# Second attention of a decoder layer: the maxima of a head pair placed behind the products of the pair before, and the next batch's token statistics placed inside the loop

**Profiler page.** The page is one execution under the profiler, slowest core; times in us unless marked ns, Lnnn a source line. Parts: engine busy times, 40 slices in busy tenths (PEclk is TensorE's granted clock), DMA queues, the critical chain, the costliest instruction groups (busy, mean ns, idle before and its releaser), DMA issues.

```text
span 1207.0 us, 19483 instructions
## 1 busy us (share of the span) xinstructions
PE 1119.0 (93%) x7089; PEld 780.4 (65%) x7105; DVE 850.8 (70%) x1980; ACT 636.2 (53%) x1535; POOL 365.8 (30%) x443
## 2 busy tenths in 40 slices
PE   3289999999999999999999999999998899999997
PEld 2156676767677666767676766677675566666665
DVE  4778878886888788788868887887887433334333
ACT  1464667486747856683867477556845322121221
POOL 0643245244414532451345055323523200000000
PEclk9789999999999999999999999999999899999999
DMA  7030100010001001000100020010012000000000
GB/s 261 12 95 10 40 10 1 10 40 10 1 10 49 1 5 45 10 1 10 40 9 2 10 49 1 1 40 1 1 71 75 1 0 1 18 1 18 1 18 18
DMA packets 14777, 30.05 MB, mean 25 GB/s; under 512 B 4762, under 2 KB 8602, under 8 KB 13082
## 3 DMA queue, kind: packets, MB, share of 16 engines
q1 hardware_dynamic: 14682, 28.80, 7.8%
HBM read 25.03 MB, written 3.77 MB: 24 GB/s over the span
## 4 chain that ended last, share of the span: by engine, by line
PE 67%; DVE 14%; POOL 10%; issue 5%; ACT 2%; SPq 1%; DMA 1%; another core or an unknown queue 0%; POOLq 0%; DVEq 0%; ACTq 0%
PE psO L363 9%; PE psO L514 8%; PE psT L496 8%; PE psS L712 7%; PE psO L737 7%; PE psO L530 6%; PE psS L610 5%; POOL q_r L1418 4%; POOL ee L1441 4%; PE psO L523 4%; PE psS L465 2%; PE psS L435 2%; DVE g L904 2%; POOL pn L1441 2%; DVE ee L982 2%
## 5 line engine op out<-in xcount | busy, mean ns | idle before, releaser
L1441 POOL TENSOR_TENSOR ee<-ee,rec 128x512 f32<-128x512 f32 (+1 forms) x256 | 236.1, 933 | 192.3 <-DVE rec L986 192.3
L496 PE MATMUL psT<-ident,ee 128*128 128x128 f32 x896 | 121.4, 275 | 22.2 <-POOL ee L1441 17.5
L496 PEld LDWEIGHTS psT<-ident,ee 128*128 128x128 f32 x896 | 102.0, 141 | 60.2 <-POOL ee L1441 34.9
L1287 ACT ACTIVATE ee<-psS,sbias,q_r 128x130 f32<-128x130 f32 (+1 forms) x256 | 128.6, 526 | 20.9 <-DVE sbias L886 20.9
L1397 ACT ACTIVATE g<-psS,inb 128x512 f32<-128x512 f32 x64 | 43.9, 687 | 168.7 <-DVE g L1137 157.0
L514 PE MATMUL psO<-pt,v 128*64 128x256 f32 (+1 forms) x1024 | 125.1, 365 | 0.0
L898 DVE COPY pt<-psT 128x512 f32<-128x512 f32 (+1 forms) x128 | 78.6, 614 | 60.6 <-PE psT L496 59.1
L712 PE MATMUL psS<-g,w_a 128*128 128x512 f32 x256 | 117.4, 602 | 0.8 <-ACT g L1387 0.8
L737 PE MATMUL psO<-w_b,g 128*128 128x256 f32 x512 | 115.6, 379 | 0.0
L982 DVE CUSTOM_DVE_ANT_0 ee<-ee,g 128x256 f32<-128x256 f32 x256 | 106.1, 469 | 5.9 <-ACT ee L1327 5.9
L737 PEld LDWEIGHTS psO<-w_b,g 128*128 128x128 f32 x512 | 97.3, 190 | 16.1
(11 more groups left out here) (185 smaller groups left out, 2181.5 us busy)
## 6 DMA issues: line engine op xcount, KB each, us to landing
w_b<-lr_d SPq DMA_DIRECT2D x24, 192.0 KB
inb<-in_x SPq DMA_DIRECT2D x8, 256.0 KB, 2.7
inb<-in_x_t SPq DMA_DIRECT2D x8, 256.0 KB, 2.6
inb<-in_box_i SPq DMA_DIRECT2D x8, 256.0 KB, 3.5
inb<-in_ctx_t SPq DMA_DIRECT2D x8, 256.0 KB, 2.9
w_a<-in_w_in SPq DMA_DIRECT2D x1, 2048.0 KB, 8.7
w_b<-in_w SPq DMA_DIRECT2D x1, 2048.0 KB, 9.1
out<-g SPq DMA_DIRECT2D x16, 128.0 KB, 1.8
```

The lines of the kernel that those rows point to most:

```text
L496: mm = nc.tensor.transpose(psT[:, hh, lo:lo + P], src, ident[:, :])
L1287: nc.scalar.activation(ee[:, s % 3, t, hh, 0:n], psS[:, 2 * (s % 2) + hh, lo:lo + n], ACT.Exp, bias=sbias[:, s, j:j + 1], scale=q_r[:, t, ...
L1441: return nc.gpsimd.tensor_tensor(dst, ee[:, i % 3, t, :, lo:lo + n], rec[:, i, 2 * t:2 * t + 2].unsqueeze(2).broadcast_to([P, 2, n]), ALU. ...
```

**Old kernel.**

| | before |
|---|---|
| time, median of 3 (lowest to highest) | 1208.81 us (1208.32 to 1209.27) |
| time of the profiled execution | 1208.81 us |
| its span | 1207.0 us |
| TensorE matmul busy | 1119.0 us, 93% |
| VectorE busy | 850.8 us, 70% |
| ScalarE busy | 636.2 us, 53% |
| GpSimd busy | 365.8 us, 30% |
| granted TensorE clock, mean | 0.984 |

**Task.**

```python
def attn(x, gamma, Wq, Wkv, q_scale, k_scale, null_kv, Wout):   # 16 heads of 64, one shared k, v
    ...
    attn = jax.nn.softmax(sim, axis=-1)
    ...
def xattn(queries, keys, values, boxes, Wq, bq, Wk, bk, Wv, bv, Wo, bo, Wg, bg):
    emb = box_relational_embedding(boxes)
    g = jax.nn.relu(jnp.einsum('bnmd,hd->bhnm', emb, Wg) + bg[None, :, None, None])
    q = (queries @ Wq.T + bq).reshape(b, nq, H, D_K).transpose(0, 2, 1, 3)
    k = (keys @ Wk.T + bk).reshape(b, nk, H, D_K).transpose(0, 2, 1, 3)
    v = (values @ Wv.T + bv).reshape(b, nk, H, D_V).transpose(0, 2, 1, 3)
    a = jnp.einsum('bhqd,bhkd->bhqk', q, k) / jnp.sqrt(jnp.float32(D_K))
    mn = jax.nn.softmax(jnp.log(jnp.clip(g, 1e-06, None)) + a, axis=-1)
    out = jnp.einsum('bhqk,bhkd->bqhd', mn, v).reshape(b, nq, H * D_V)
    return out @ Wo.T + bo
...
```

**Change tried.** In the second attention's loop on VectorE, step s took the maxima of pair s first and then the products, row sums and reciprocal of pair s-1. It now does the latter first. The statistics and the normalisation of the next batch's tokens, which stood between the last relational blocks ahead of the loop, now stand at the ends of steps 0 and 1 of it. The instructions themselves are the same, and no other engine's list is changed.

```diff
--- before.py
+++ after.py
@@ -956,22 +956,11 @@
                     for half in range(2):
                         relational(n, half)
                 then(nc.vector.tensor_tensor(x1[:, :, :], x1[:, :, :], bo[:, :].unsqueeze(1).broadcast_to([P, NT, D]), ALU.add))
-                if not last:
-                    token_statistics(b, then)
-                for half in range(2):
-                    relational(6, half)
-                if not last:
-                    tokens(b)
-                for half in range(2):
-                    relational(7, half)
+                for n in (6, 7):
+                    for half in range(2):
+                        relational(n, half)
 
                 for s in range(STEPS):
-                    i = CH + s
-                    if s < CH:
-                        dve.wait_ge(s_sc, b * NPAIR + i + 1)
-                        four = psS[:, 2 * (i % 2):2 * (i % 2) + 2, :].rearrange("p h (t s) -> p t h s", t=NT)
-                        nc.vector.tensor_reduce(nmx[:, i, :].rearrange("p (t h) -> p t h", t=NT), four, AX.X, ALU.max,
-                                                negate=True).then_inc(s_bias, 1)
                     if 1 <= s <= CH:
                         i = CH + s - 1
                         dve.wait_ge(s_exp, b * 4 * NPAIR + 4 * (i + 1))
@@ -984,9 +973,19 @@
                                     psum_e[:, i, 2 * t + hh:2 * t + hh + 1]))
                         then(*steps)
                         nc.vector.reciprocal(rec[:, i, :], psum_e[:, i, :]).then_inc(s_rec, 1)
+                    i = CH + s
+                    if s < CH:
+                        dve.wait_ge(s_sc, b * NPAIR + i + 1)
+                        four = psS[:, 2 * (i % 2):2 * (i % 2) + 2, :].rearrange("p h (t s) -> p t h s", t=NT)
+                        nc.vector.tensor_reduce(nmx[:, i, :].rearrange("p (t h) -> p t h", t=NT), four, AX.X, ALU.max,
+                                                negate=True).then_inc(s_bias, 1)
                     if 2 <= s < CH + 2:
                         take_probs(CH + s - 2, 4 * P)
                     if not last:
+                        if s == 0:
+                            token_statistics(b, then)
+                        if s == 1:
+                            tokens(b)
                         if s == 4:
                             key_norms(b, then)
                         if s == 6:
```

**Estimate beforehand.** The prediction took TensorE, nearly gapless in the second attention, as the bound: transposes of pair 2 come 2.2 us later, plus 0.3, so 8 x 2.5 = 20 us, giving 1229 us, between 1215 and 1237.

**Effect.** Slower: a run takes 1.3% more time than it did.

| | before | after |
|---|---|---|
| time, median (lowest to highest) | 1209.04 us (1208.32 to 1209.33) | 1224.5 us (1223.12 to 1225.69) |
| ratio | | 1.0129, 95% interval 1.0111 to 1.0146 |
| span of the profiled execution | 1207.0 us | 1224.2 us |
| one batch (2nd to 5th, by the first exponentials of the second attention) | 111.46 us | 113.55 us |
| last batch, from those to the first transpose of the feed-forward | 44.77 us | 47.39 us |

The kernel is slower by 15.5 us of the medians. The two profiled executions differ by 17.2 us, as that of the changed kernel took 1226.01 us, a little above its median. The rows account for the 17.2 us: seven batches of 113.55 - 111.46 = 2.09 us and 47.39 - 44.77 = 2.6 us in the last.

What follows compares the result with a forecast made beforehand.

Steps and rivals of the forecast that it cites:

- That the maxima ran beside the exponentials of the pair before: Second attention, before the change: VectorE takes the maxima of pair s while ScalarE runs the exponentials of pair s-1.
- The loop's length: Second attention: one turn is maxima 1.23, exponentials 1.57, products up to the reciprocal 1.49, hand-overs about 0.15: 4.45 us.
- Where it reaches TensorE: TensorE's transposes of pair 2 wait for ScalarE's copy of pair 1, behind pair 3's exponentials: 2.2 us later.
- The allowance of 0.3 us: Added in each batch to the 2.2 us delay, for the token work and ScalarE's own queue.
- The later pairs: From pair 4 on TensorE's own step, about 4.9 us, sets the pace; the loss neither grows nor is won back.
- the loop holds on: Last batch: less TensorE work between, so the loop holds longer; loss taken as the same or a little more.
- That taking the token work out ahead of the loop shortens nothing: VectorE's token work stood before a wait for TensorE, so removing it there shortens nothing.
- The gain that was named: Reciprocal and GpSimd's scaling up to 1.2 us earlier, products not meeting GpSimd; could close TensorE's 0.41 us gap.
- The strongest way to the other side: Earlier scaling closes TensorE's gaps (0.4 to 0.5 us a batch), slower exponentials hide in its queue: 1204 us; faster 0.05.

**Why the time grew, and which steps of the forecast held.**

**The main cause.** In the kernel before, VectorE took the row maxima of head pair s ahead of the products and the reciprocal of pair s-1. The change put them behind, and the products wait for ScalarE's exponentials of pair s-1, which wait for the maxima of pair s-1. Maxima, exponentials and products became one loop through two engines with one turn for every pair, where in the old order the maxima of pair s stood behind the products of pair s-2, so that a turn covered two pairs. Each pair now starts 4.43 us after the one before, while TensorE went from the scores of pair 1 to those of pair 5 in 3.9 us a step in the mean in the kernel before (355.96 to 371.47 us, with one gap of 0.41 us). TensorE, 93% busy before and the engine that sets the end, got gaps of 0.68, 0.86 and 1.06 us ahead of its transposes of pairs 0, 1 and 2 in each of seven batches. Three measurements carry this. With the loop order changed alone, the kernel took 1225.23 us, the same as the 1224.5 us of the whole change. With the new order and products over half of the keys, which shortens a product by 0.13 us, the turn shrank to 3.90 us and the time to 1210.5 us: 1.55 us less a batch, which is three turns' worth. And with ScalarE's copies of the transposed probabilities, which TensorE's next transposes wait for, moved ahead of the exponentials, the changed kernel took 1208.68 us. That is 15.8 us less, where the same edit takes only 4.1 us off the kernel before (1207.93 to 1203.84 us): so most of the loss reaches TensorE through these copies.

**That the maxima ran beside the exponentials of the pair before: not what the rows show.** The forecast said that, before the change, VectorE takes the maxima of pair s while ScalarE runs the exponentials of pair s-1. In the kernel before, the exponentials of pair 0 run from 355.74 to 357.31 us and the maxima of pair 1 start at 357.14, those of pair 1 from 358.40 to 359.97 and the maxima of pair 2 start at 360.13. The maxima of pairs 1 to 4 started when TensorE's scores were there, and overlapped the exponentials by 0.17 us at most. What the old order spared them was the wait for the products of pair s-1. The forecast's sum of a turn does not use that overlap, so it holds without it.

**The loop's length: right.** The forecast put one turn, of maxima, exponentials, products and hand-overs, at 4.45 us (its terms add up to 4.44). The trace shows 4.43 us for pair after pair.

**Where it reaches TensorE: right in the place.** The forecast said that ScalarE's copy of pair 1 stands behind the exponentials of pair 3, and that TensorE's transposes of pair 2 wait for it, 2.2 us later than before. They start 15.80 us after the first exponentials against 13.70 before, 2.10 us later, and 0.1 us after the copy ends. The delay is spread over three gaps, of which the forecast named only the last. And this way carries only part of it: with the copies ahead of the exponentials in both kernels the change still costs 0.60 us a batch (111.39 against 110.79 us), against 2.09 us with the copies behind (113.55 against 111.46 us). Once the copies no longer hold TensorE, GpSimd's scaling does, with 0.62 us ahead of pair 2. Whether the moved token work has a part in the 0.60 us was not tried.

**The allowance of 0.3 us: the term that was off.** The forecast added 0.3 us a batch for the token work and for ScalarE's queue, and so came to 8 x 2.5 = 20 us. With the token work left at its old place a batch took 113.53 us, with it moved 113.55: it costs nothing there, since it lies in the time for which VectorE waits for the exponentials (the normalisation ends at 365.82 us, the products behind it start at 365.97). The copy of pair 1, ScalarE's queue included, ended 15.70 us after the first exponentials, where the forecast without its allowance had 15.9. Seven batches lost 2.09 us each and the last 2.6, 17.2 us in the profiled executions and 15.5 us in the medians; the forecast of 1229 us was 4.5 us too high, inside its range. The change is clear of the noise: the interval of the ratio is 1.0111 to 1.0146, and the forecast had 0.91 on slower.

**The later pairs: right.** The loss was said neither to grow nor to be won back from pair 4 on. The transposes of pair 7 start 401.52 - 359.95 = 41.57 us after the first exponentials, against 395.24 - 355.74 = 39.50 before, 2.07 us later, much as those of pair 2 are (2.10). With the new order in steps 5 to 10 alone a batch grew by 0.24 us only. In the last batch, where TensorE has little between the transposes, the loop holds on, as forecast: its gaps ahead of them are 8.13 us in all, against 5.22 us before, and it is longer by 2.6 us.

**That taking the token work out ahead of the loop shortens nothing: right.** With the new loop order its place made no difference (1225.23 us at the old place, 1224.5 us at the new). With the old loop order the token work moved alone made the kernel slower by 1.8 us (1210.01 against 1208.24 us). There the maxima of pair 2 stand on the way to TensorE, and the normalisation ahead of them pushed them back by 1.09 us, of which 0.41 us a batch was left, as the first product behind them no longer met GpSimd's scaling. The two parts of the change do not add up: the waits that one makes hide the other.

**The gain that was named: real, and worth nothing.** The products do not meet GpSimd's scaling any more: they take 422 ns each instead of 469, and VectorE is busy 831 us instead of 851. Its waits for the exponentials meanwhile grew from 5.9 to 49.6 us. The reciprocal of pair 0 did come earlier, 3.10 us after the first exponentials instead of 4.03, that of pair 1 only by 0.16 us, and that of pair 2 later by 0.62 us. The strongest way to the other side, that the earlier reciprocal closes TensorE's small gaps before the loop delays anything, did not come: a gap of 0.68 us opens already ahead of the transposes of pair 0. By the order of ScalarE's list and its rows, they wait for a buffer that ScalarE finishes reading at 366.66 us, behind the exponentials of pair 1; that wait was not tried by itself.

**What to carry to other kernels.**

When two pieces of work of one engine change places, ask of the one that moves back what it now stands behind, and whether that waits for something which the moved piece itself feeds on another engine. If so, a loop through two engines arises; add up one turn of it from the rows and compare it with the step of the engine that sets the end, stretch by stretch: here a turn of 4.43 us cost 2.09 us a batch with early steps of 3.9 us in the mean, and 0.24 us where only the steps of 4.87 us had it. Count also how many pairs one turn covers, as the new order changed that from two to one. Less busy time on an engine that is not the bottleneck (20 us less here) says nothing of the end, and what a consumer waits for can be a small copy queued behind the slow instruction rather than that instruction itself: moving such a copy ahead took 4.1 us off the kernel before as well.

**What the runs showed of the hardware.**

A product on VectorE with both inputs in SBUF is held while GpSimd's scaling, which also reads SBUF, is under way. In the kernel before, the first product of pair 1 starts at 361.27, while the scaling of 360.03 to 362.07 runs:

```profile
360.03 2.04 POOL L1441 TENSOR_TENSOR ee<-ee,rec 128x512 f32<-128x512 f32 x2 [9.25 <-DVE rec L986]
```

```profile
361.27 1.08 DVE L982 CUSTOM_DVE_ANT_0 ee<-ee,g 128x256 f32<-128x256 f32 x1
...
362.28 0.42 DVE L982 CUSTOM_DVE_ANT_0 ee<-ee,g 128x256 f32<-128x256 f32 x1
```

It takes 1.08 us, the one behind it 0.42 us. The end of the held product follows the end of the scaling: at 362.35 us, 0.28 us after it, and in the same way at 366.01, 0.28 us after that of the next scaling (363.69 + 2.04). In the changed kernel, where the scaling runs beside the maxima (input in PSUM) and the copy, the mean of all products falls from 469 to 422 ns, 106.1 to 93.7 us in all, and the maxima are not slowed beside the scaling: they take 1.19 us there. In the kernel before they take 1.23 us both beside it (at 360.13) and with GpSimd idle (at 357.14). The normalisation, one SBUF input and one SBUF output in fp32, is held too: 1.56 us for two beside the scaling, 0.73 us alone.

The Trainium skill, page "SBUF — State Buffer", section "Who interferes with whom", has the port pair that VectorE shares with GpSimd as an exclusive lock: a VectorE instruction with two SBUF inputs contends with a GpSimd instruction that reads SBUF, and a reduction does not. This case's traces agree, with 1.08 us against 0.42 for the product, and 1.19 us for the maxima beside the scaling.

With the token work moved alone, GpSimd's own scaling, whose spans are rough in the profile, took 2.17 us for two instructions where VectorE's normalisation had started 0.16 us ahead of it, against 2.04 us elsewhere. The same page of the Trainium skill says that the order of issue decides who waits; in that run both were held for a while, the normalisation (1.43 us instead of 0.73) more than the scaling. Instruction by instruction, the first of the two normalisations started ahead and took 0.39 us, and the scaling instruction that started 0.16 us behind it took 1.12 us instead of 1.04; the second normalisation then took 1.13 us. So the normalisation was held by one of the two scaling instructions, not by both.
